# Causal attention in a decoder: two heads' short units joined, head layout of two batches inside the unit loop

### What is the reference?

```python
x = x + _L3_attn_ref(_layernorm(x, axis=-1), Wq, bq, Wk, bk, Wv, bv, Wo, bo, gamma, beta)

def _L3_attn_ref(x, Wq, bq, Wk, bk, Wv, bv, Wo, bo, gamma, beta):
    q = split_heads(x @ Wq + bq)                      # (B, 16, T, 8)
    k = split_heads(x @ Wk + bk)
    v = split_heads(x @ Wv + bv)
    att = jnp.einsum('bhtd,bhsd->bhts', q, k) * (1.0 / math.sqrt(Dh))
    causal = jnp.tril(jnp.ones((T, T), dtype=bool))
    att = jnp.where(causal[None, None], att, -jnp.inf)
    att = jax.nn.softmax(att, axis=-1)
    o = jnp.einsum('bhts,bhsd->bhtd', att, v)
    y = o.transpose(0, 2, 1, 3).reshape(B, T, N_EMBD) @ Wo + bo
    mu = jnp.mean(y, axis=-1, keepdims=True)
    var = jnp.var(y, axis=-1, keepdims=True)
    return (y - mu) * jax.lax.rsqrt(var + EPS) * gamma + beta
```

### What does the change do?

In each half of a batch (two layouts), the units of two blocks of queries (c = 2) and those of one block (c = 3) now cover both layouts in one unit. A batch has 12 units instead of 16. A unit of four or three blocks still has one layout. The matmuls of scores and values are the same in number and size; there are fewer, wider exponentials and diagonal clearings. The looks are dealt over 11 of the 12 units.

The layouts of batches 2 and 3 leave the stretch ahead of the units and go into the units 2, 4, 7 and 9 of batches 0 and 1. The layouts of batch 1 stay ahead of the units, and all layouts of batches 1 to 3 now take a place in the ring of PSUM bank pairs, in place of banks 6 and 7. The dense projections of batches 2 and 3 and the value projections move forward accordingly, and batch 3 gets buffers of its own for the high and low parts.

```diff
-    GROUPS, UNITS, KEEP, LAG, AHEAD = 4, 16, 4, 3, 4
+    GROUPS, UNITS, HALF, KEEP, LAG, AHEAD = 4, 12, 6, 4, 3, 4
-    per_unit = [(0, 1, 2, 2) * 3 + (0, 1, 0, 0)] + [(0, 2, 2, 2) + (0, 1, 2, 2) * 2 + (0, 2, 2, 0)] * 2
+    units = [(js, c) for j in (0, 2) for js, c in (((j,), 0), ((j + 1,), 0), ((j,), 1), ((j + 1,), 1), ((j, j + 1), 2), ((j, j + 1), 3))]
+    per_unit = [(1, 1, 2, 2, 1, 2, 1, 2, 2, 2, 0, 0)] + [(2, 2, 2, 2, 2, 2, 2, 2, 2, 2, 0, 0)] * 2
+    LAY_AFTER, LAY_AT, V_AFTER = (5, 8, 11, 14), (2, 4, 7, 9), (3, 7, 10)
...
+            def lay(b, j):
+                i = place["k_out", GROUPS * (b - 1) + j]
+                reuse(i)
+                pe.wait_ge(s["low"], 2 * b)
+                put(both(i)[:, 0:S], q_choice, q_low[slot[b]], q_high[slot[b]], j).then_inc(s["q_sp"], 1)
+                put(both(i)[:, S:], k_choice, k_low[slot[b]], k_high[slot[b]], j).then_inc(s["k_sp"], 1)
...
             def weigh(u, p):
...
-                for gl in range(2):
-                    rows = sl(2 * p + gl, 32)
-                    mm = nc.tensor.matmul(both(i)[:, gl * S:][:, 0:w], kr[b][rows, j * S + c * P:][:, 0:P], qr[b][rows, j * S + c * P:][:, 0:w],
-                                          start=True, stop=True, tile_position=(rows.start, 0))
+                for n, j in enumerate(js):
+                    for gl in range(2):
+                        rows = sl(2 * p + gl, 32)
+                        mm = nc.tensor.matmul(both(i)[:, gl * S + n * w:][:, 0:w], kr[b][rows, j * S + c * P:][:, 0:P], qr[b][rows, j * S + c * P:][:, 0:w],
+                                              start=True, stop=True, tile_position=(rows.start, 0))
...
             for at in range(LOOKS):
                 look(at)
-                if at == 1:
-                    dense(2)
-                if at in (8, 13, 18):
-                    project_v((at - 3) // 5)
-                elif at >= 4 and at < 18:
-                    lay_q((at + 1) // 5, (at + 1) % 5)
-                    lay_k((at + 1) // 5, (at + 1) % 5)
-                if at == 8:
-                    dense(3)
+                if at < 2:
+                    dense(at + 2)
+                if at in V_AFTER:
+                    project_v(V_AFTER.index(at) + 1)
+                if at in LAY_AFTER:
+                    lay(1, LAY_AFTER.index(at))
...
             for u in range(B * UNITS + LAG):
                 b, m = divmod(u, UNITS)
                 if u < B * UNITS:
-                    if m % TB == 0:
-                        pe.wait_ge(s["q_shifted"], u // TB + 1)
+                    pe.wait_ge(s["q_shifted"], GROUPS * b + max(units[m][0]) + 1)
...
+                    if b + 2 < B and m in LAY_AT:
+                        lay(b + 2, LAY_AT.index(m))
+                if b + 1 < B and m == 11:
+                    turn_most(b + 1)
                 if 0 <= u - LAG < B * UNITS:
                     values(u - LAG)
...
-                if b + 1 < B and m == 15:
-                    turn_most(b + 1)
```

More of the change, by code:

```diff
@@ L3091, in looks_in @@
         return range(looks_by(b, m), looks_by(b, m + 1)) if b + 1 < B and m + 1 < UNITS else range(0)
-    ring = [("most", at) for at in range(LOOKS + AHEAD)]
+    ring = []
+    for at in range(LOOKS + AHEAD):
+        ring.append(("most", at))
+        if at in LAY_AFTER:
+            ring.append(("k_out", LAY_AFTER.index(at)))
     for u in range(B * UNITS):
+        b, m = divmod(u, UNITS)
         more = list(looks_in(u))
         ring += [("weights", 2 * u)] + [("most", at) for at in more[:-1]] + [("weights", 2 * u + 1)] + [("most", at) for at in more[-1:]]
+        if b + 2 < B and m in LAY_AT:
+            ring.append(("k_out", GROUPS * (b + 1) + LAY_AT.index(m)))
     place = {item: i for i, item in enumerate(ring)}
@@ L3110, in causal_attention @@
         q_full, k_full = ([k.big[:, (32 + 2 * n + i) * S:][:, 0:S] for n in range(2)] for i in range(2))
-        q_low, q_high, k_low, k_high = ([over("part", gone_at + 4 * (4 * n + i) * S, S) for n in range(2)] for i in range(4))
+        third = [past_at + 4 * S, dead_at + 16 * S, gone_at + 32 * S, gone_at + 36 * S]
+        q_low, q_high, k_low, k_high = ([over("part", gone_at + 4 * (4 * n + i) * S, S) for n in range(2)] + [over("part", third[i], S)] for i in range(4))
+        slot = (0, 1, 0, 2)
         q_choice, k_choice = ([over("choice", at, S) for at in ats] for ats in ((spare_at, spare_at + 4 * S), (spare_at + 8 * S, past_at)))
@@ L3142, in _ @@
                     pool.wait_ge(s["dense"], n)
-                    nc.gpsimd.tensor_copy(high[b % 2], full[b % 2]).then_inc(s["high"], 1)
+                    nc.gpsimd.tensor_copy(high[slot[b]], full[b % 2]).then_inc(s["high"], 1)
                     pool.wait_ge(s["high"], n)
-                    nc.gpsimd.tensor_tensor(low[b % 2], full[b % 2], high[b % 2].bitcast(F32), ALU.subtract).then_inc(s["low"], 1)
+                    nc.gpsimd.tensor_tensor(low[slot[b]], full[b % 2], high[slot[b]].bitcast(F32), ALU.subtract).then_inc(s["low"], 1)
             for n in range(2):
@@ L3164, in _ @@
             for u in range(B * UNITS):
+                js, c = units[u % UNITS]
                 for p in range(2):
                     pool.wait_ge(s["weights"], 2 * u + p + 1)
-                    diagonal = pt[u % KEEP][:, sl(p, 2 * S)].rearrange("p (g q) -> p g q", g=2)[:, :, 0:P]
-                    nc.gpsimd.affine_select(out=diagonal, in_=diagonal, pattern=[[0, 2], [1, P]], compare_op=ALU.is_ge, fill=0.0,
+                    w = (TB - c) * P
+                    diagonal = pt[u % KEEP][:, sl(p, 2 * S)].rearrange("p (g q) -> p g q", g=2)[:, :, 0:len(js) * w].rearrange("p g (j w) -> p g j w", w=w)[:, :, :, 0:P]
+                    nc.gpsimd.affine_select(out=diagonal, in_=diagonal, pattern=[[0, 2], [0, len(js)], [1, P]], compare_op=ALU.is_ge, fill=0.0,
                                             base=0, channel_multiplier=-1).then_inc(s["kept"], 1)
@@ L3193, in dense @@
                 pe.wait_ge(s["y_ready"], b + 1)
[L3194 to L3197, removed]
+                if b == 1:
+                    pe.wait_ge(s["v_out"], 1)
+                if b > 1:
+                    pe.wait_ge(s["dense"], 2 * b - 3)
                 nc.tensor.matmul(k.ps[6], k.w["L3_attn_Wq"], y[:, sl(b)], start=True, stop=True).then_inc(s["q_ps"], 1)
@@ L3200, in dense @@
                     pe.wait_ge(s["k_first"], GROUPS)
[L3201 to L3204, removed]
+                if b > 1:
+                    pe.wait_ge(s["dense"], 2 * b - 2)
                 nc.tensor.matmul(k.ps[7], k.w["L3_attn_Wk"], y[:, sl(b)], start=True, stop=True).then_inc(s["k_ps"], 1)
-            def lay_q(b, j):
-                if b == 0:
[L3209 to L3213, removed]
-                else:
[L3215 to L3240, removed]
@@ L3242, in project_v, with put, lay_first @@
-            def project_v(b):
-                pe.wait_ge(s["q_out"], GROUPS * (b + 1))
+            def put(out, choice, low, high, j):
+                nc.tensor.matmul(out, choice[1][:, sl(j, P)], low, start=True, stop=False)
+                return nc.tensor.matmul(out, choice[0][:, sl(j, P)], high, start=False, stop=True)
+            def lay_first(j):
+                pe.wait_ge(s["chosen"], 6)
+                pe.wait_ge(s["first_low"], 1)
+                after(pe, s["q_out"], j - 1)
+                if j == 1:
+                    pe.wait_ge(s["y_ready"], 2)
+                put((k.ps[6], k.ps[0])[j % 2], q_choice, q_low[0], q_high[0], j).then_inc(s["q_sp"], 1)
+                pe.wait_ge(s["first_low"], 2)
+                after(pe, s["k_first"], j - 1)
+                put((k.ps[7], k.ps[1])[j % 2], k_choice, k_low[0], k_high[0], j).then_inc(s["k_sp"], 1)
@@ new lines, in lay, with project_v @@
+            def lay(b, j):
[4 more added lines that the diff above has]
+                put(both(i)[:, S:], k_choice, k_low[slot[b]], k_high[slot[b]], j).then_inc(s["k_sp"], 1)
+            def project_v(b):
+                if b == 0:
+                    pe.wait_ge(s["q_out"], GROUPS)
+                elif b == 1:
+                    pe.wait_ge(s["dense"], 5)
+                else:
+                    pe.wait_ge(s["v_out"], b)
@@ L3277, in turn_most @@
             def turn_most(b):
-                pe.wait_ge(s["k_out"], GROUPS * (B - 1))
-                after(pe, s["divided"], 2 * b - 1)
+                pe.wait_ge(s["dense"], 6)
+                after(pe, s["sums_ln"], 2 * b - 1)
                 pe.wait_ge(s["m_ready"], TB * (b + 1))
@@ L3286, in weigh @@
                 b, m = divmod(u, UNITS)
-                j, c = divmod(m, TB)
+                js, c = units[m]
                 i, w = place["weights", 2 * u + p], (TB - c) * P
                 reuse(i)
-                for gl in range(2):
-                    rows = sl(2 * p + gl, 32)
-                    mm = nc.tensor.matmul(both(i)[:, gl * S:][:, 0:w], kr[b][rows, j * S + c * P:][:, 0:P], qr[b][rows, j * S + c * P:][:, 0:w],
```

(80 more changed lines are left out.)

### What did one profiled run look like?

How to read it: one execution, slowest core, us unless ns; L and a number is a source line. 1 busy time by engine, 2 the same in 40 slices (tenths; PEclk the granted TensorE clock), 3 DMA queues, 4 the chain that set the end, 5 groups by cost and what they waited for, 6 DMA issues and landing times. The chain is left out here.

```text
span 1880.7 us, 48837 instructions
## 1 busy us (share of the span) xinstructions
PE 1655.0 (88%) x19250; PEld 1180.5 (63%) x19266; DVE 1132.3 (60%) x2407; ACT 980.1 (52%) x2325; POOL 721.2 (38%) x987
## 2 busy tenths in 40 slices
PE   8784899775699999999999878899999988988885
PEld 5333899333457888989888753567996645433332
DVE  5534445559556777877775433766657856564334
ACT  4651444548586666666664435334553244445652
POOL 1103312306256777666775201373006632323101
PEclk9996899996799999999999989899999998788998
DMA  7401687000041000000000040424643200000100
GB/s 300 177 2 54 202 243 214 27 1 1 1 155 40 26 15 25 14 15 25 15 18 22 26 201 2 121 88 114 170 133 85 66 4 1 1 1 1 41 1 24
DMA packets 75923, 125.59 MB, mean 67 GB/s; under 512 B 10728, under 2 KB 55152, under 8 KB 74320
## 3 DMA queue, kind: packets, MB, share of 16 engines
q1 hardware_dynamic: 67696, 106.69, 17.7%
q0 software_dynamic: 6912, 15.61, 2.7%
q10 hardware_dynamic: 1088, 0.13, 0.0%
HBM read 83.73 MB, written 38.67 MB: 65 GB/s over the span
## 5 line engine op out<-in xcount | busy, mean ns | idle before, releaser
L2947 DVE SCALAR_TENSOR_TENSOR big<-bank,pack,big 128x256 f32<-128x256 f32 (+2 forms) x384 | 181.4, 474 | 39.3 <-ACT mask L2836 24.1
L2643 PE MATMUL bank<-y,pack 128*128 128x262 f32 (+1 forms) x384 | 134.8, 436 | 5.4 <-DVE big L2947 5.0
L2174 ACT ACTIVATE pack<-bank 128x512 f32<-128x512 f32 x96 | 57.6, 600 | 154.8 <-PE bank L834 126.2
L3497 DVE TENSOR_REDUCE part<-bank 128x8 f32<-128x1024 f32 (+1 forms) x80 | 95.9, 1221 | 68.6 <-PE bank L3273 68.5
L2553 POOL TENSOR_TENSOR big<-big,mask 128x256 f32<-128x256 f32 (+1 forms) x128 | 93.8, 733 | 107.3 <-DVE big L2947 106.1
L2835 ACT ACTIVATE big<-bank,pack 128x256 f32<-128x256 f32 x192 | 91.1, 474 | 82.9 <-PE bank L2643 77.5
L3468 ACT ACTIVATE pt<-bank 128x1024 f32<-128x1024 f32 (+3 forms) x128 | 83.9, 704 | 88.6 <-PE bank L3292 88.1
L1979 POOL DMA_INDIRECT pack<-results,where x64 | 67.5, 1055 | 150.8 <-PE bank L2049 139.5
L832 PE MATMUL bank<-yh,wl 128*128 128x512 f32 x192 | 113.2, 589 | 7.0 <-DVE a L2330 7.0
L2630 PEld LDWEIGHTS bank<-big 128*128 128x128 f32 x896 | 113.1, 193 | 7.0 <-issue 1.2
L2630 PE MATMUL bank<-big 128*128 128x128 f32 x896 | 115.9, 277 | 0.0
(11 more groups left out here) (686 smaller groups left out, 4438.4 us busy)
## 6 DMA issues: line engine op xcount, KB each, us to landing
big<-in_experts SPq DMA_DIRECT2D x46, 516.0 KB
big<-in_big SPq DMA_DIRECT2D x1, 9216.0 KB, 25.9
gate<-big SPq DMA_DIRECT2D x32, 256.0 KB
z<-gate SPq DMA_DIRECT2D x16, 512.0 KB
pack<-routing SPq DMA_DIRECT2D x60, 128.0 KB
wide_sorted<-big SPq DMA_DIRECT2D x5, 1472.0 KB, 13.1
pack<-in_pack SPq DMA_DIRECT2D x1, 5908.5 KB, 21.0
pack<-wide_sorted SPq DMA_DIRECT2D x16, 256.0 KB, 3.2
```

The lines of the kernel that those rows point to most:

```text
L2643: nc.tensor.matmul(haloed(i)[:, :, 3 - halo:], k.w["L2_attn_qkv_w"][:, sl(m, P)], tokens, start=True, stop=True).then_inc(s["raw"], 1)
L2947: ins = nc.vector.scalar_tensor_tensor(out=d, in0=conv_in(i, back), scalar=weight(i, 3 - back), in1=d, op0=ALU.mult, op1=ALU.add)
L3497: nc.vector.tensor_reduce(dst, src, AX.X, ALU.max).then_inc(s["most"], 1)
```

### How fast was the old version?

| | |
|---|---|
| median of 3 runs | 1882.25 us (1879.63 to 1886.99) |
| the profiled execution | 1882.42 us, span 1880.7 us |
| TensorE matmuls busy | 1655.0 us, 88% |
| VectorE busy | 1132.3 us, 60% |
| ScalarE busy | 980.1 us, 52% |
| GpSimd busy | 721.2 us, 38% |
| unit loop of causal attention | first exponential at 1583.0 us, last at 1753.9 us |
| mean granted clock of TensorE | 0.93 of full speed |

### What was predicted before the run?

The prediction took TensorE to bound the causal attention stage. Its terms, -7 ahead of the units, +13.6 layouts, -5 idle time filled and -4 joining, gave -2.4 us, about 1878.5 us, range 1866 to 1889 us.

### Faster or slower?

Change in run time: -0.48%.

The changed kernel takes 1872.99 us (median of 20 runs, 1861.58 to 1886.84), the kernel before 1882.99 us (20 runs). The ratio is 0.9952, with a 95% interval of 0.9933 to 0.9970, so the change wins about 0.48%, 9 to 10 us. The profiled execution of the changed kernel took 1868.48 us, 4.5 us under its median, with a span of 1866.8 us. Its difference to the profile before (13.9 us) is therefore larger than the typical one.

What follows compares the result with a forecast made beforehand.

Steps and rivals of the forecast that it cites:

- Only TensorE's idle time can be won, since no matmul goes: Causal attention stage: TensorE bounds it and no matmul goes, so only its idle time, about 25 us, can change.
- Joining saves 4 us by fewer waits: Among the units: 32 fewer, longer ring steps give fewer waits for reductions and exponentials, saving 4 us.
- The stretch ahead wins 7 us: Ahead of the units: eight layouts leave, 13.6 us of TensorE, but VectorE's reductions limit the win to 7 us.
- The layouts cost 13.6 us less 5 us of idle time filled: Among the units: the moved layouts bring back 13.6 us of TensorE, of which 5 us fill idle time.
- The sum: Whole kernel: -7 + 13.6 - 5 - 4 = -2.4 us, a little more if the clock stays high, about 1878.5 us.
- The clock: Ahead of the units: a less dense stretch could let the clock stay high longer, winning a little more; no size given.

### Why was the prediction right in its outcome, and what it had wrong?

The forecast was 1878.5 us within 1866 to 1889, a small gain; measured were 1872.99 us. Below, the "stretch ahead" runs from the first look (a step of scores for the row maximum) to the first exponential of the unit loop, the "units" from the first to the last exponential. A bank place is one of the three pairs of PSUM banks that looks and scores share.

- **The main cause.** Joining the short units of two layouts made the kernel faster. With joining alone, all layouts left ahead of the units, the kernel took 0.9901 of its time (0.9863 to 0.9938), and the units 152.5 us instead of 170.9. Moving the layouts alone made it slower, 1.0037 (1.0013 to 1.0061).
- **"Only TensorE's idle time can be won, since no matmul goes": this step failed.** TensorE's idle time in the units was 19.6 us before and 19.1 us after, while its busy time fell from 151.3 to 145.3 us, in spite of eight more layouts. With joining alone, busy time gave 15.1 of the 18.4 us. Busy time is not work alone. It holds a fixed part of each step (at full clock about 0.15 us of a values step and 0.20 us of a score step, by estimate 5.6 us for sixteen units) and some waiting: four score matmuls of 256 columns took 0.32 us, and 0.78 us where the second pair had to wait for its bank place. It is also longer at the lower clock.
- **"Joining saves 4 us by fewer waits": the term that was mis-sized.** It was 18.4 us in the units with joining alone, and 20.6 us between the medians of one session. The recorded waits for a bank place fell only from 12.9 to 11.5 us. The forecast priced those waits and put the step itself at nothing. With only the units of one block joined, the units fell by 10.4 us at the clock of before (0.79 against 0.80).
- **Rivals.** With the units of two layouts alternating but not joined, the median was 3.7 us below that of the old order, against 19.0 us for the whole change, so the order is a small part at most. Three units of lag cover more time when units are longer. But in the kernel before, the values matmuls waited only 0.2 us in the units and their weight loads 0.6 us for GpSimd, so there was little to win by that. One more unit of lag made the kernel 1.35% slower, at a clock of 0.69, and so settles nothing. Joining also takes exponentials off ScalarE, and no run separates this. The waits of TensorE's matmuls for exponentials didn't fall with it (6.3 us before, 9.1 with joining alone).
- **"The stretch ahead wins 7 us": nearly right.** It went from 42.7 to 37.0 us in the change and in the run with the layouts moved alone, 5.7 us, with VectorE busy 31.9 of 37.0 us.
- **"The layouts cost 13.6 us less 5 us of idle time filled": right in size beside single units.** Moved alone they added 10.2 us to the units (170.9 to 181.1), although only 1.1 us of idle time was filled (19.6 to 18.5). Their matmuls took 18.5 us in the changed kernel, since some ran at the 1.2 GHz level. The prediction had said that a layout costs more there, but left this out of its sum. Beside joined units they added 11.9 us in one profile and 16.5 us in another, that of the slowest of twelve executions (152.5 to 164.4 and 169.0). With what they win ahead of the units, moving them cost 6.2 us in all beside single units and 7.8 us beside joined ones (1870.8 to 1878.6), where the forecast had 1.6. So the layouts gave back over a third of what joining won. Joining alone was the faster kernel by the medians, though single executions overlap (1863.5 to 1878.6 us against 1873.3 to 1889.8).
- **The sum.** The terms gave -2.4 us and the forecast allowed a little more for the clock. On the chip of the separate runs the whole change won 12.8 us, in the first measurement 10.0. The measured time lies in the range because the range is wide, 23 us against a forecast gain of 4, and because the layouts were 4.6 us dearer than forecast, against joining's 14 us or more in the other direction. That is in part luck.
- **The clock** was left as a side remark: a less dense stretch ahead would let it stay high longer. It was the other way round. TensorE was as dense there as before (busy 92% of the stretch both times), and the granted clock fell from 1.00 to 0.84. In the units the mean clocks were 0.80, 0.79 and 0.79 with single units, 0.83, 0.85 and 0.82 with both kinds joined, but 0.79 with one kind joined. By estimate from the mean clocks, and from a step that takes 0.85 us at full clock and 1.51 at the lower level, the clock makes some 7 of the 18.4 us. Why it was higher was not found, and two profiles of the same changed kernel differ by 4.6 us at clocks of 0.85 and 0.82.

How the 18.4 us divide is thus known in estimates only: some 7 us of clock, 5.6 us or more of fixed parts (more where the clock is low), 3.3 us of idle time, and waits that show as busy.

For the fixed part there is a rule that fits. The Trainium skill, page "TensorEngine Tiling (Array Packing)", section "Key Properties", says that changing the tiling mode, not just the tile, drains TensorE. Here every unit goes from 32-row tiles (scores) to 32-column tiles (values) and back. The trace agrees: the same eight score matmuls of 256 columns take 0.44 us until values matmuls start, and 0.34 us until looks start, which have the tiles of the scores. That the switch is the whole of the fixed part was argued, not shown, since no run removed switches and kept the steps.

### What carries over to other kernels?

Where TensorE shows 90% busy with many short steps of a few matmuls, compare the time of a step with n and with 2n matmuls of one shape, from its start to the start of the next step. What doesn't double is a fixed part, which merging steps wins back even though no matmul goes. A step that takes twice as long as its twin may hold a wait that is shown as busy. A two-part change deserves each part alone: here joining won 20.6 us and moving the layouts gave 6 to 8 back. Moving work out of a stretch is worth only as much as the next engine allows there, and it is paid for where TensorE is as dense and at times at half clock.

### What did the runs show of the hardware?

In the first batch of units the granted clock was at its lower level (0.50, 1.2 GHz) for much of the time in every kernel: its mean over that batch was 0.51 to 0.72. With joining alone, in stretches of 6 us:

```profile
1573.50:1579.50 6.00, 6.00 (x36) 3.98 (x36) 4.21 (x4) 3.98 (x7) 0.00 (x0) 1.00 0.01 3
1579.50:1585.50 6.00, 4.30 (x38) 3.05 (x37) 5.52 (x6) 1.18 (x2) 0.00 (x0) 0.88 0.00 0
1585.50:1591.50 6.00, 6.00 (x34) 3.25 (x32) 5.21 (x8) 0.01 (x1) 0.00 (x0) 0.50 0.00 0
1609.50:1615.50 6.00, 6.00 (x36) 2.67 (x38) 1.80 (x4) 1.99 (x3) 1.37 (x4) 0.50 0.00 0
```

The clock falls in the stretch in which TensorE is busy 4.30 of 6 us, and 24 us later it is still 0.50 with 6.00 of 6 us busy. The Trainium skill, page "TensorE: Matmul & The Clock Gate", section "Part 1: The HAM clock gate", says that the clock depends on how busy TensorE has been, and that activity releases the lower level. The fall agrees with it. The long stay at 0.50 does not, as the profile shows TensorE busy for the whole of both later stretches. Why the clock stayed low was not found.

The one outcome that no theory had goes with the clock: with one more unit of lag between scores and values, the units ran at a mean clock of 0.69, against 0.80, and took 18.9 us more. By estimate from the mean clocks, 118 us of them were at the lower level instead of 68. At 0.44 us for each, that is 22 us, enough for the whole loss.

A step can start while the one before still shows as busy: eight values matmuls of 128 columns are shown for 0.43 us, and the next step starts 0.39 us after them.
